# A fused two-layer decoder on one core: the first self attention as one unrolled pipeline of 32 groups

## The edit

`attention0` is written anew; what it computes is the same.

- The 32 groups are one unrolled sequence with no loop and no end of a pair. In step n TensorE makes the scores of group n, the transposes of group n-3, half of a fill, the value product of group n-4 and the Wo product of group n-5.
- The projections take x and the weights split into high and low float32r parts: three float32r matmuls of 256 columns in place of one float32 matmul. The parts are made on ScalarE and VectorE (first six pieces of the weights, and x) and GpSimd (other six).
- The scores contract over 64 rows, with no zero padding: even heads lie in rows 0 to 63, odd heads in rows 64 to 127, and their results go to two banks.
- The scale is applied as q is copied out of PSUM. ScalarE's exponential takes the negated maximum as its bias, so it runs once per head (128x128) in place of once per group. VectorE sums the probabilities, and GpSimd divides them, before they are transposed.
- In the value product the values are the stationary operand (64 columns) and the transposed probabilities move (128 columns); even and odd heads write the PSUM rows 0 to 63 and 64 to 127. The output comes out transposed, so the transposes at the end of a pair are gone.
- GpSimd's other work (key blocks, experts' weights) is dealt out, about one key block and half an expert per step.
- The sixteen later loads leave the setup block for the start of the attention block; the table `pick` is loaded and cast at the start of the second layer's self attention.

The core of the diff, new lines:

```diff
+        G = PAIRS * 2 * H // NG
+        TURN, VALUE, OUT = 3, 4, 5
...
+            fb = [ps(f"fill{j}") for j in range(2)]
+            score = [ps(f"score{j}", (P, 4, P)) for j in range(2)]
+            tb = [ps(f"turn{j}", (P, NG, P)) for j in range(2)]
+            ob = ps("pv", (P, 4, P))
+            yb = ps("y", (P, 4, P))
...
+                            pe.matmul(out, w[0], x[0], start=True, stop=False)
+                            pe.matmul(out, w[0], x[1], start=False, stop=False)
+                            mm = pe.matmul(out, w[1], x[0], start=False, stop=True)
...
+                for n in range(G + OUT):
+                    f, b = divmod(n, 2)
+                    if n < G:
+                        pe.wait_ge(S["fill_out"], 3 * f + 2)
+                        if n >= 1:
+                            pe.wait_ge(S["biased"], 2 * n)
+                        for h in range(NG):
+                            row = slice(DH0 * (h % 2), DH0 * (h % 2) + DH0)
+                            at = slice(P * b, P * b + P)
+                            mm = pe.matmul(score[h % 2][:, h // 2, :], qT[f % 2][row, h // 2, at],
+                                           kT[f % 2][row, h // 2, at], start=True, stop=True)
...
+                    t = n - TURN
+                    if 0 <= t < G:
+                        pe.wait_ge(S["normed"], t + 1)
...
+                            mm = pe.transpose(tb[t % 2][:, h, :], p[t % 4][:, h, :], ident)
...
+                    t = n - VALUE
+                    if 0 <= t < G:
+                        pe.wait_ge(S["turned_out"], t + 1)
...
+                        if t >= 1:
+                            pe.wait_ge(S["oT_out"], t)
+                        for h in range(NG):
+                            mm = pe.matmul(ob[DH0 * (h % 2):DH0 * (h % 2) + DH0, h // 2, :],
+                                           v[(t // 2) % 3][:, t % 2, DH0 * h:DH0 * h + DH0], pT[t % 2][:, h, :],
+                                           start=True, stop=True)
...
+                        for h in range(NG):
+                            act.activation(p[n % 4][:, h, :], s[n % 2][:, h, :], ACT.Exp,
+                                           bias=least[:, n % 4, h:h + 1]).then_inc(S["exp_done"], 1)
...
+                for n in range(G + OUT + 1):
+                    if n < G:
+                        hg = (n // 2) % 4
+                        dve.wait_ge(S["scores_done"], 2 * n + 2)
+                        if n >= 2:
+                            dve.wait_ge(S["exp_done"], NG * (n - 1))
+                        for half in range(2):
+                            own_heads = slice(half, NG, 2)
+                            dve.tensor_tensor(s[n % 2][:, own_heads, :], score[half][:, 0:2, :],
+                                              bias0[:, NG * hg + half:NG * hg + NG:2, :], ALU.add).then_inc(S["biased"], 1)
+                        dve.wait_ge(S["biased"], 2 * n + 2)
+                        dve.tensor_reduce(least[:, n % 4, :], s[n % 2][:, :, :], AX, ALU.max,
+                                          negate=True).then_inc(S["max_done"], 1)
+                    t = n - 1
+                    if 0 <= t < G:
+                        dve.wait_ge(S["exp_done"], NG * (t + 1))
+                        dve.tensor_reduce(total[:, t % 4, :], p[t % 4][:, :, :], AX, ALU.add).then_inc(S["sum_done"], 1)
...
+                        dve.reciprocal(r[:, t % 4, :], total[:, t % 4, :]).then_inc(S["recip_done"], 1)
+                    t = n - VALUE
+                    if 0 <= t < G:
+                        dve.wait_ge(S["pv_done"], 2 * t + 2)
...
+                        dve.tensor_copy(oT[:, b, 2 * hg:2 * hg + 2, :], ob[:, 0:2, :]).then_inc(S["oT_out"], 1)
...
+                for k in range(6):
+                    split_late(k)
+                for n in range(G):
+                    pool.wait_ge(S["recip_done"], n + 1)
+                    pool.tensor_tensor(p[n % 4][:, :, :], p[n % 4][:, :, :], free(r[:, n % 4, :], [[1, NG], [0, P]]),
+                                       ALU.mult).then_inc(S["normed"], 1)
+                    if n % 16 == 0:
+                        split_keys(n // 16)
+                    key_block(n)
+                    if n % 2 == 1 and n < G - 1:
+                        split_expert(n // 2)
```

More of the change, by code:

```diff
@@ L329, in attention0, with sem @@
         SC = float(DH0) ** -0.5
-        G = 2 * H // NG
+        G = PAIRS * 2 * H // NG
+        FILLS = G // 2
+        WIDE = NG * DH0
+        TURN, VALUE, OUT = 3, 4, 5
         with ExitStack() as st:
[L332 to L338, removed]
+            sb, ps, _ = tools(st, "a0_")
+            mine = []
+            def sem(name):
+                mine.append(nc.alloc_semaphore(f"a0_{name}"))
+                return mine[-1]
+            x_hi, x_lo = (sb(n, [P, T], F32R) for n in ("x_hi", "x_lo"))
+            w_hi, w_lo = (sb(n, [P, 3, H * DH0], F32R) for n in ("w_hi", "w_lo"))
+            qT = [sb(f"qT{j}", [P, 2, PT2]) for j in range(2)]
+            kT = [sb(f"kT{j}", [P, 2, PT2]) for j in range(2)]
+            v = [sb(f"v{j}", [P, 2, WIDE]) for j in range(3)]
+            s = [xn_all[:, NG * j:NG * j + NG, :] for j in range(2)]
+            p = [sb(f"p{j}", [P, NG, P]) for j in range(4)]
             pT = [sb(f"pT{j}", [P, NG, P]) for j in range(2)]
-            m = sb("m", [P, 2, NG])
-            r = sb("r", [P, 2, NG])
-            o = sb("o", [P, 2, H * DH0])
+            least = sb("least", [P, 4, NG])
+            total = sb("total", [P, 4, NG])
+            r = sb("r", [P, 4, NG])
             oT = sb("oT", [P, 2, 8, P])
-            y = sb("y", [P, 2, P])
-            pick_f = sb("pick_f", [CKV, E0 * P])
             raw = [sb(f"raw{j}", [P, 3 * P]) for j in range(2)]
@@ L360, in attention0, with rest_loads @@
             block = st.enter_context(nc.Block())
[L361 to L373, removed]
+            def rest_loads(sp):
+                sp.dma_start(wo[:, :, :], a["L0_attn_Wo"].rearrange("(c p) n -> p c n", p=P)).then_inc(ld_rest, 16)
+                n = 1
+                for l, tag in ((0, "L0_xattn_"), (1, "L1_xattn_")):
+                    sp.dma_start(wqx[l][:, :], a[tag + "Wq"]).then_inc(ld_rest, 16)
+                    sp.dma_start(wox[l][:, :], a[tag + "Wo"]).then_inc(ld_rest, 16)
+                    sp.dma_start(wq_three[l][:, :, :].rearrange("p g m -> p (g m)"), a[f"wq_three{l}"]).then_inc(ld_rest, 16)
+                    n += 1
+                    sp.dma_start(wv[CKV:CKV + 1, P * l:P * l + P], a[tag + "bv"].rearrange("(o n) -> o n", o=1)).then_inc(
+                        ld_rest, 16)
+                    n += 3
+                for k, name in enumerate(("L0_attn_bo", "L0_xattn_bo", "L1_attn_bout", "L1_attn_b2", "L1_attn_gamma",
+                                          "L1_attn_beta", "L1_xattn_bo")):
+                    sp.dma_start(rows[:, k, :], a[name].rearrange("(o n) -> o n", o=1).to_broadcast([P, P])).then_inc(ld_rest, 16)
+                    n += 1
+                assert n == REST_LOADS
@@ L375, in _, with raw_part, part @@
+            def raw_part(what, hg):
+                at = slice(WIDE * hg, WIDE * hg + WIDE)
+                return (wq[:, at], wkv[:, at], wkv[:, H * DH0 + WIDE * hg:H * DH0 + WIDE * hg + WIDE])[what]
+            def part(w, what, hg):
+                return w[:, what, WIDE * hg:WIDE * hg + WIDE]
             @block.tensor
             def _(pe):
[L377 to L403, removed]
-                        else:
[L405 to L459, removed]
-                        if n == G - 1 and not last:
-                            pe.wait_ge(S["xs_ready"], i + 2)
-                            fill(12)
-                    if last:
-                        context_values(3)
-                    pe.wait_ge(S["normed"], G * (i + 1))
-                    for t in range(4):
-                        b, half = divmod(t, 2)
-                        if t < 2 and not last:
-                            pe.wait_ge(S["fill_out"], 16 * i + fills_out(14 - t))
-                        if t < 2 and last:
-                            pe.wait_ge(S["cv_out"], 2 * (2 + t) + 2)
-                        if t >= 2:
-                            pe.wait_ge(S["oT_act"] if t % 2 == 0 else S["oT_dve"], 2 * i + 1)
-                        for c in range(4):
-                            at = P * (4 * half + c)
-                            mm = pe.transpose(fb[t % 2][:, P * c:P * c + P], o[:, b, at:at + P], ident)
-                        mm.then_inc(S["oT_done"], 1)
-                    for b in range(2):
-                        pe.wait_ge(S["oT_act"], 2 * i + b + 1)
-                        pe.wait_ge(S["oT_dve"], 2 * i + b + 1)
-                        for c in range(8):
-                            mm = pe.matmul(ob[0][:, b, :], oT[:, b, c, :], wo[:, c, :], start=(c == 0), stop=(c == 7))
@@ new lines, in fill @@
+                def fill(f, what):
+                    i, hg = divmod(f, 4)
```

(211 more changed lines are left out.)

197 lines of the change are left out of this document (40 added, 157 removed).

## The computation

```python
xn = layer_norm(x)                                   # (8, 128, 128)
q, k, v = heads(xn @ Wq), heads(xn @ Wk), heads(xn @ Wv)   # 16 heads of 64
dots = einsum('bhid,bhjd->bhij', q, k) * 64 ** -0.5 + rel_bias   # 128 x 128 per head
attn = softmax(dots, axis=-1)
out = einsum('bhij,bhjd->bhid', attn, v)             # heads joined: 1024 channels
x = x + out @ Wo + bo
```

## Baseline

| what | value |
| --- | --- |
| time, median of three runs | 623.65 us (623.09 to 624.17) |
| the profiled execution: its time, and its span | 623.19 us, 621.4 us |
| busy share of the span: PE, DVE, ACT, POOL | 83%, 61%, 53%, 36% |
| setup block: last weight load issued, median time to landing | 9.88 us, 7.8 us |
| setup block: end of SyncE's issuing, start of the attention block | 20.45 us, 20.91 us |
| first score matmul; last write of x in this attention, ended | 27.31 us; 180.10 us |
| stretch of 120 to 140 us, busy: PE, DVE, ACT, POOL; granted clock | 18.08, 10.88, 9.95, 0.00 us; 1.00 |
| PE in the attention: transposes of probabilities, products with Wo, 96 projections | 20.3, 14.9, 52.8 us |
| PE in the attention: the cross attention's values | 4.1 us |

### One profiled run, no edit

How to read it: one execution, slowest core, us unless ns; L and a number is a source line. 1 busy time by engine, 2 the same in 40 slices (tenths; PEclk the granted TensorE clock), 3 DMA queues, 4 the chain that set the end, 5 groups by cost and what they waited for, 6 DMA issues and landing times. The chain is left out here.

```text
span 621.4 us, 10016 instructions
## 1 busy us (share of the span) xinstructions
PE 516.0 (83%) x3233; PEld 410.9 (66%) x3233; DVE 380.5 (61%) x881; ACT 330.5 (53%) x588; POOL 224.3 (36%) x249
## 2 busy tenths in 40 slices
PE   4598988989967987689998699774678867999996
PEld 2487988978855665568886377634356645777774
DVE  4275684756645475456665437655746638788875
ACT  3264453645524566345555516430446727798893
POOL 1649586000013365136664191001201264445510
PEclk9699999999987699589999569968779968899998
DMA  6894631000021800034441100000266001111101
GB/s 210 226 230 120 173 93 57 0 0 1 1 61 44 192 27 1 1 116 135 129 124 43 51 1 2 0 0 2 72 154 164 2 1 34 35 35 53 49 0 34
DMA packets 34153, 41.54 MB, mean 67 GB/s; under 512 B 4778, under 2 KB 26084, under 8 KB 33892
## 3 DMA queue, kind: packets, MB, share of 16 engines
q1 hardware_dynamic: 33268, 40.48, 24.0%
q10 hardware_dynamic: 848, 0.60, 0.4%
HBM read 30.53 MB, written 8.18 MB: 62 GB/s over the span
## 5 line engine op out<-in xcount | busy, mean ns | idle before, releaser
L1935 DVE TENSOR_TENSOR e_h_lo<-e_h,e_h_hi 128x512 fp32r<-128x512 f32 x60 | 49.4, 852 | 16.1 <-ACT e_h_hi L1796 16.0
L1205 POOL TENSOR_TENSOR e_gc<-e_g,e_c 128x512 f32<-128x512 f32 x32 | 42.0, 1312 | 41.6 <-ACT e_g L1188 22.8
L898 ACT ACTIVATE x_pT<-x_turn 77x1024 f32<-77x1024 f32 x32 | 32.7, 1021 | 32.5 <-PE x_turn L844 32.5
L1792 ACT ACTIVATE e_h<-e_h,m_b 128x512 f32<-128x512 f32 x64 | 43.6, 687 | 10.4 <-PE e_h L1694 10.4
L180 POOL TENSOR_TENSOR rstd<-var,eps_pow 128x4 f32<-128x4 f32 x8 | 8.3, 1039 | 98.6 <-DVE var L170 98.4
L844 PE MATMUL x_turn<-consts,x_p 128*77 128x128 f32 x256 | 39.4, 302 | 4.5 <-ACT x_p L903 4.5
L844 PEld LDWEIGHTS x_turn<-consts,x_p 128*77 128x77 f32 x256 | 31.4, 163 | 13.9 <-ACT x_p L903 12.4
L1164 ACT ACTIVATE e_h_hi<-e_h 128x512 fp32r<-128x512 f32 x34 | 21.5, 633 | 34.2 <-DVE e_h L1247 26.0
L1253 DVE TENSOR_TENSOR e_h_lo<-e_h,e_h_hi 128x512 fp32r<-128x512 f32 x34 | 23.8, 699 | 25.9 <-ACT e_h_hi L1164 25.2
L1796 ACT ACTIVATE e_h_hi<-e_h 128x512 fp32r<-128x512 f32 x64 | 38.5, 631 | 0.0
L425 PE MATMUL a_score<-a_kT,a_qz 128*128 128x128 f32 x256 | 34.6, 278 | 0.4 <-DMA rows<-in_L_xattn_bo 0.4
(11 more groups left out here) (291 smaller groups left out, 1465.7 us busy)
## 6 DMA issues: line engine op xcount, KB each, us to landing
e_c<-spread SPq DMA_DIRECT2D x32, 256.0 KB, 3.2
x_ks<-kstack SPq DMA_DIRECT2D x16, 462.0 KB, 5.8
kstack<-a_blk_hi SPq DMA_DIRECT2D x16, 308.0 KB, 5.1
m_w<-in_L_ffn_W SPq DMA_DIRECT2D x16, 256.0 KB, 3.1
a_raw<-in_experts SPq DMA_DIRECT2D x17, 192.0 KB, 2.3
kstack<-a_blk_lo SPq DMA_DIRECT2D x8, 308.0 KB, 5.0
su_reversed<-scratch SPq DMA_DIRECT2D x1, 1024.0 KB, 5.8
w_wkv<-in_L_attn_Wkv SPq DMA_DIRECT2D x1, 1024.0 KB, 7.8
```

The lines of the kernel that those rows point to most:

```text
L898: act.activation(pT[k % 2][:, :, :], tb[0:NKV, :, :], ACT.Copy).then_inc(S["turned_out"], 1)
L1205: pool.tensor_tensor(gc[k % 2][:, :], g[u % 2][:, :], c[k % NC][:, :], ALU.mult).then_inc(S["weighted"], 1)
L1792: act.activation(h[half][f], hb[f][:, :], ACT.Gelu, bias=b1[j][:, f:f + 1]).then_inc(S["gelu_done"], 1)
L1935: dve.tensor_tensor(h_lo[half][f][:, :], h[half][f], h_hi[half][f][:, :].bitcast(F32), ALU.subtract).then_inc(S["lo_done"], 1)
```

## On the chip

Run time went down by 5.4%.

The kernel takes 589.27 us (median of four runs, 588.59 to 590.78) beside 623.37 us for the kernel before on the same chip. The ratio is 0.946, with a 95% interval of 0.943 to 0.949. The profiled execution spans 586.8 us, where the one before spanned 621.4 us. Of the kernel with all heads in one half, told further down, two of four executions (621.34 and 622.08 us) were in the chip's slower state and are left out of its time.

What follows compares the result with a forecast made beforehand. TensorE was taken to bound the first self attention: 61 + 16 + 16 + 39 = 132 us. With 22.5 + 31 x 4.2 + 11 it ends near 164 us, against 180, giving 608 us, range 597 to 622.

Steps and rivals of the forecast that it cites:

- the price of float32r: First self attention's projections: three float32r matmuls of 256 columns take 0.64 us against 0.55; 96 make 61 us against 52.8.
- The forecast's own sum: First self attention before the change: its groups sum to about 168 us of TensorE; the new sum is 132 us.
- forecast step of 4.2 us: First self attention after the change: 4.1 us of TensorE per group, with gaps about 4.2 us a step.
- The halves: Scores and value products on separate rows or columns of the array: from 34.6 and 32.1 us to about 16 each.
- The row that spoke for half: Cross attention's value products: 16 matmuls in four column groups take 0.62 us, against 8 in 1.28 for padded scores.
- Transposes and Wo's products: First self attention: transposes, Wo and context values stay, 39 us together.
- TensorE as the bound: First self attention: TensorE busy 18.08 of 20 us in its middle; other engines' work fits beneath the new step.
- First scores at 22.5 us: Start of first self attention: last weights land near 17.7 us, so scores start near 22.5 instead of 27.3 us.
- The last group's passage: End of first self attention: 11 us for the last group through six engines' work and the last key store.
- GpSimd's division: First self attention: 1.31 us for a division; with the dealt-out work GpSimd takes 3 to 3.3 us per group.
- The stages behind: Everything after the first self attention keeps its time; the attention ends 16 us earlier, near 164 against 180 us.
- the strongest way to end slower: First self attention: 64-row halves run serially, GpSimd and VectorE slow each other; step 5.1 us, kernel 635; slower 0.10.

## Looking back

### Why the prediction was right in its way and wrong in its size

**The main cause of the measured outcome.** TensorE sets the pace of this attention before and after, and its time for eight groups (four heads of one sequence each) fell from 38.2 to 29.6 us, from 4.8 to 3.7 us for a group. In us, read from start to start: scores and value products of even and odd heads run together in the two halves of the array (13.9 to 9.9 us for eight groups, 16 for the 32); TensorE's waits fell from 4.2 us for each pair of sequences, for the softmax's chain and the outputs at the pair's end, to 1.3 us, for VectorE's sum into x (11.6 in all); the output's transposes are gone (2.4 us, 9.6 in all); projections and transposes of probabilities are 0.9 us cheaper (3.6 in all); Wo's products, taken in small pieces, cost 1.5 us more (6 in all, given back). These terms make 34.8 us, and the two sums differ by 4 x 8.6 = 34.4 us. The first scores also start 4.3 us earlier. Filling and emptying the one long pipeline gives 4.0 us back: from the first scores to the last write of x the kernel after takes 122.4 us, where 32 steps of 3.7 us are 118.4. 34.4 + 4.3 - 4.0 is the 34.7 us by which the stage ended earlier.

What the runs show of it: with all heads in one half of the array (a kernel that leaves out the odd heads' own scores) the kernel took 613.1 us in place of 589.27 us and the stage 26.5 us more. That is more than the 16 us that the halves gained, since operands in one half cost more than the full-size ones of the kernel before (1.09 against 0.90 us for four heads' scores). With two steps of lag between scores and transposes in place of three it took 598.74 us and the stage 8.8 us more; TensorE's waits for the division were 8.1 us in place of 1.2. With the sixteen late loads back in the setup block it took 595.35 us, the stage 5.1 us more. These losses do not add up to the gain, since each part was undone alone.

**The step that failed: the price of float32r.** The forecast priced a float32r matmul of 256 columns as half of the recorded mean of one of 512 columns, 428 ns, so 0.21 us, and from that made the projections dearer: 0.64 us for three float32r matmuls against 0.55 us for a float32 one. A record's length is no price: a float32r matmul of 256 columns starts 0.12 us after the one before it, while each record is 0.28 us long. That mean of 428 ns also mixes two clocks, records of 0.63 us at a granted clock of 0.50 and of 0.40 us at 1.00. The price could have been read from the kernel before, in the starts of its expert stage once the granted clock is 1.00 (263.2 to 264 us): 0.24 us apart for 512 columns, though every record is 0.40 us long (the last line is the attention's first matmul, for what follows):

```profile
263.09 0.41 PE L1103 MATMUL e_gate<-e_x_lo,we_hi 128*128 128x512 f32 x1
263.34 0.40 PE L1104 MATMUL e_gate<-e_x_hi,we_lo 128*128 128x512 f32 x1
263.58 0.40 PE L1102 MATMUL e_up<-e_x_hi,we_hi 128*128 128x512 f32 x1
...
21.47 2.04 PE L392 MATMUL a_fill<-a_xs,w_wq 128*128 128x256 f32 x4 [7.55 <-ACT a_xs L519]
```

The forecast's own sum was a sign of it: 168 us of TensorE for the groups, in an attention that has 158.6 us from its first matmul at 21.47 us to its last write of x at 180.10 us. Lengths that overlap were counted twice.

The Trainium skill warns of this in Perfetto Trace Analysis, section Identifying the Most-Contended Engine: since matmuls are pipelined, how busy TensorE's matmul row is says little of how near it is to its limit. The trace agrees, with 0.28 us records that start 0.12 us apart.

So the projections take 10.0 / 8 = 1.25 us per group, not 61 / 32 = 1.91 us. With float32 projections put back alone the kernel took 598.95 us and the stage 6.4 us more, where the forecast's prices made it 8 us less. This one term is 0.66 us per step, 20 us over 31 steps: as much as the whole distance between the forecast step of 4.2 us and the measured mean of 3.55 us, and about that between 608 us and 589 us. That it is the whole is luck, since the other misses cancel. The halves cost 1.23 us per group in place of the 1.0 us forecast: they were to halve scores and value products, and brought them from 0.90 to 0.645 us and from 0.84 to 0.59 us, read from start to start. The row that spoke for half, 1.28 us for eight padded score records, stood in a stretch with a granted clock of 0.86. Transposes and Wo's products cost 1.05 us; with the context values and the gaps, 1.3 us had been forecast for them. The wait of 1.3 us in every eighth step, which the forecast did not have, is made up by the short first steps.

**What held.** TensorE as the bound, with VectorE at 56.9, ScalarE at 56.9 and GpSimd at 64.1 of 80 us (40 to 120 us) beneath it. First scores at 22.5 us were forecast and came at 22.97 us, behind the weights' landing near 17.7 us, as forecast. The last group's passage was put at 11 us and took 12.5 us. GpSimd's division took 1.04 us, not the 1.31 us it was priced at. The stages behind kept their time. Of the strongest way to end slower, halves one after the other while GpSimd and VectorE slow each other, the first part was the right one to fear: with all heads in one half, in both products, the kernel took 613.1 us, a step of 4.3 us and not 5.1 us. Of the second part the trace shows no sign: VectorE's maximum over 128x512 took 686 ns before and after.

### What to carry to other kernels

Price TensorE's work from start to start in the timeline, at full clock, and never from the mean length of its records or from the busy sum of one line among several that interleave; compare float32 and float32r in that way before deciding that a split into three matmuls is dearer. Operands of 64 rows or 64 columns paid here only with the heads spread over both halves of the array: 16 us against the padded operands of before, and 26.5 us in the stage against the same small operands all in one half. A pipeline without ends of pairs gains its waits only if its lag covers the longest chain of the other engines: here one step less gave 8.8 us back. What is left to gain in this kernel is seen in its trace too: three waits of 1.3 us, in which the first Wo product of a pair of sequences waits until VectorE has added the last pair's result to x; no run tried to remove them.

### What was not expected of the hardware

The order of the four heads did not matter. With the heads of one half issued back to back (592.12 us) the starts still came in pairs, 13 to 14 ns apart in place of 6 to 7 ns, and scores and value products kept 0.65 and 0.59 us. With all heads in one half, no two records of the scores, and none of the value products, started closer than 0.109 us, so such pairs are hardly neighbours in the program's order. The reading that fits is that the two halves are fed as two streams, and a matmul of the free half starts ahead of an earlier one of the busy half; the trace does not name the head of a record, so this is argued and not shown.

Switching between kinds of matmul costs time. Wo's four records take 0.64 us within a step, and in the block at the end of a pair before, 32 took 3.57 us, 0.11 us each. In the kernel after, the first of Wo's records starts 0.20 us after the last value product and the second 0.21 us after the first; the next two follow at 0.11 us. The Trainium skill says in TensorEngine Tiling (Array Packing), section Key Properties, that a change of the tiling mode drains TensorE. The trace does not single that out: wide starts of 0.15 to 0.21 us stand where a step goes from one kind to the next, but also where both kinds take the whole array (0.20 us at the first projection behind the transposes, and 0.165 us at the scores of the kernel before). What one change costs by itself was not measured.
